# Interaction kernel: both matmul stages in tiles of 64 rows by 32 columns

## What was changed

Stage 1 writes its 128 output rows in four column tiles of 32, so a unit is eight matmuls of 64 rows by 32 columns. Stage 2 is cut in two halves of 64 rows: eight matmuls of the same shape, the halves add into two PSUM banks, and a round is 32 steps (two units each) where a bank took 16; one copy then moves both banks. The selector has one column of ones. PSUM has eight banks, so the turns and the extra turn have no bank of their own any more: they take a place in the rotation of the three pairs. The first layer reads its five blocks of `z_sb` in the order 0, 1, 4, 2, 3. The rows of `W_top1` are laid out on the host to match.

```diff
...
 XSLOTS = 20
 TSLOTS = 3
 PSLOTS = 4
-ZUNITS = 32
-ZBANKS = NU // ZUNITS + 1
+STRIP = 32
+ROUND = 32
+ZBANKS = 2 * NB // ROUND + 1
 EXTRA = DENSE + FEATURES
 MLP_STEPS = ("h1 first", "h1 second", "h2", "y")
 
...
 
 
 ORDER = program_order()
-USERS = [e for e in ORDER if e[0] in ("unit", "mlp")]
+USERS = [e for e in ORDER if e[0] in ("unit", "mlp", "turn", "extra")]
 SLOT = {e: (n % TSLOTS, USERS[n - TSLOTS] if n >= TSLOTS else None) for n, e in enumerate(USERS)}
-
-
-def turned_before(event):
-
-
-    before = ORDER[:ORDER.index(event)]
-    return sum(e[0] == "turn" for e in before), sum(e[0] == "extra" for e in before)
 
 
 def program(nc, ids, dense, tables, kw, w1, w2, columns, y):
...
         h2_sb = sb("h2_sb", [P, H2 // P, CHUNK])
         y_sb = sb("y_sb", [1, CHUNK])
         ident = sb("ident", [P, P])
-        selector = sb("selector", [P, 62])
+        selector = sb("selector", [P, 2 * STRIP - 1])
         ids_sb = sb("ids_sb", [P, CHUNKS, FEATURES * TILES], I32)
         extra_sb = sb("extra_sb", [P, 2, TILES, P])
 
         ps_t = ctx.enter_context(nc.psum_tensor("ps_t", [P, 2 * TSLOTS, CHUNK], F32))
-        ps_z = ctx.enter_context(nc.psum_tensor("ps_z", [P, CHUNK], F32))
-        ps_x = ctx.enter_context(nc.psum_tensor("ps_x", [P, CHUNK], F32))
+        ps_z = ctx.enter_context(nc.psum_tensor("ps_z", [P, 2, CHUNK], F32))
 
         weights_in = sem("weights_in")
         k_in = [sem(f"k_in{s}") for s in range(KBLOCKS)]
...
                 if before[0] == "unit":
                     pe.wait_ge(product_ready, before[1] + 1)
                     return
+                if before[0] == "turn":
+                    pe.wait_ge(x_ready, before[1] + 1)
+                    return
+                if before[0] == "extra":
+                    pe.wait_ge(extra_copied, before[1] + 1)
+                    return
                 c, step = before[1]
                 if step == "h1 first":
                     pe.wait_ge(h1_ready, c * (H1 // P) + 2)
...
                 else:
                     pe.wait_ge(y_ready, c + 1)
 
-            def turn_bank_free(event):
-
-                turns, extras = turned_before(event)
-                if turns:
-                    pe.wait_ge(x_ready, turns)
-                if extras:
-                    pe.wait_ge(extra_copied, extras)
-
             def turn(n):
                 pe.wait_ge(gathered[n % GSLOTS], GATHERED * (n // GSLOTS + 1))
-                turn_bank_free(("turn", n))
+                psum_free(("turn", n))
+                slot = 2 * SLOT[("turn", n)][0]
                 for t in range(TILES):
-                    ins = pe.transpose(ps_x[:, t * P:(t + 1) * P], x_rows[:, n % GSLOTS, t, :], ident[:])
+                    ins = pe.transpose(ps_t[:, slot, t * P:(t + 1) * P], x_rows[:, n % GSLOTS, t, :], ident[:])
                 ins.then_inc(turned, 1)
 
             def turn_extra(c):
                 pe.wait_ge(dense_in[c % 2], 16 * (c // 2 + 1))
                 pe.wait_ge(z_summed, PAIRS * (c + 1))
-                turn_bank_free(("extra", c))
+                psum_free(("extra", c))
+                slot = 2 * SLOT[("extra", c)][0]
                 for t in range(TILES):
-                    ins = pe.transpose(ps_x[:, t * P:(t + 1) * P], extra_sb[:, c % 2, t, :], ident[:])
+                    ins = pe.transpose(ps_t[:, slot, t * P:(t + 1) * P], extra_sb[:, c % 2, t, :], ident[:])
                 ins.then_inc(extra_turned, 1)
 
             def stage1(u):
...
                     pe.wait_ge(k_in[at // KBLOCK], 16)
                 for g, left in enumerate(unit_lefts(at)):
                     rows = slice(g * D, (g + 1) * D)
-                    ins = pe.matmul(ps_t[:, 2 * slot + g, :], k_sb[rows, at, :],
-                                    x_sb[rows, (c * PAIRS + left // 2) % XSLOTS, :], start=True, stop=True)
+                    for lane in range(0, P, STRIP):
+                        ins = pe.matmul(ps_t[lane:lane + STRIP, 2 * slot + g, :], k_sb[rows, at, lane:lane + STRIP],
+                                        x_sb[rows, (c * PAIRS + left // 2) % XSLOTS, :], start=True, stop=True)
                 ins.then_inc(t_ready, 1)
 
             def stage2(n):
                 pe.wait_ge(product_ready, 2 * n + 2)
-                bank, at = divmod(2 * n, ZUNITS)
-                if at == 0 and bank:
-                    pe.wait_ge(z_copied, bank)
-                pair = at // 2
-                for k in range(4):
-                    ins = pe.matmul(ps_z[32 * k:32 * k + 32, :], selector[:, 30 - 2 * pair:62 - 2 * pair],
-                                    product[:, (2 * n + k // 2) % PSLOTS, k % 2, :],
-                                    start=(pair == 0), stop=(pair == ZUNITS // 2 - 1))
+                round_, at = divmod(n, ROUND)
+                if at == 0 and round_:
+                    pe.wait_ge(z_copied, round_)
+                for half in range(2):
+                    rows = slice(half * D, (half + 1) * D)
+                    for k in range(4):
+                        lanes = slice(STRIP * k, STRIP * (k + 1))
+                        ins = pe.matmul(ps_z[lanes, half, :], selector[rows, STRIP - 1 - at:2 * STRIP - 1 - at],
+                                        product[rows, (2 * n + k // 2) % PSLOTS, k % 2, :],
+                                        start=(at == 0), stop=(at == ROUND - 1))
                 ins.then_inc(sums_done, 1)
 
             def mlp(c, step):
...
                 if c == 0 and step == "h1 first":
                     pe.wait_ge(weights_in, WEIGHTS)
                 if step in ("h1 first", "h1 second"):
-                    order = (*range(ZBANKS - 2), ZBANKS - 1, ZBANKS - 2)
+                    order = (*range(ZBANKS - 3), ZBANKS - 1, ZBANKS - 3, ZBANKS - 2)
                     for bank in range(2):
                         n = bank + 2 * (step == "h1 second")
                         for k in order:
                             if n == 0 and k < ZBANKS - 1:
-                                pe.wait_ge(z_copied, c * (ZBANKS - 1) + k + 1)
+                                pe.wait_ge(z_copied, c * (NB // ROUND) + k // 2 + 1)
                             elif n == 0:
                                 pe.wait_ge(extra_copied, c + 1)
                             ins = pe.matmul(ps_t[:, slot + bank, :], w1_sb[:, k, n * P:(n + 1) * P],
...
                     ins.then_inc(y_summed, 1)
 
             pe.wait_ge(consts_set, 1)
-            pe.wait_ge(selector_set, 3)
+            pe.wait_ge(selector_set, 2)
             for what, n in ORDER:
                 if what == "turn":
                     turn(n)
...
             dve.memset(extra_sb[:], 0.0).then_inc(extra_cleared, 1)
             dve.memset(selector[:], 0.0).then_inc(selector_set, 1)
             dve.wait_ge(selector_set, 1)
-            dve.memset(selector[0:D, 30:31], 1.0).then_inc(selector_set, 1)
-            dve.memset(selector[D:P, 31:32], 1.0).then_inc(selector_set, 1)
+            dve.memset(selector[:, STRIP - 1:STRIP], 1.0).then_inc(selector_set, 1)
             dve.wait_ge(extra_cleared, 1)
             for what, n in ORDER:
                 if what == "sum z":
...
                 if n >= XSLOTS:
                     c, m = divmod(n - XSLOTS, PAIRS)
                     act.wait_ge(product_ready, c * NU + last_unit(m) + 1)
-                act.copy(x_sb[:, n % XSLOTS, :], ps_x[:]).then_inc(x_ready, 1)
-
-            def copy_z(bank):
-                c, k = divmod(bank, ZBANKS - 1)
-                act.wait_ge(sums_done, (bank + 1) * (ZUNITS // 2))
+                slot = 2 * SLOT[("turn", n)][0]
+                act.copy(x_sb[:, n % XSLOTS, :], ps_t[:, slot, :]).then_inc(x_ready, 1)
+
+            def copy_z(round_):
+                c, k = divmod(round_, NB // ROUND)
+                act.wait_ge(sums_done, (round_ + 1) * ROUND)
                 if c:
                     act.wait_ge(h1_summed, c * (H1 // P))
-                act.copy(z_sb[:, k, :], ps_z[:]).then_inc(z_copied, 1)
+                act.copy(z_sb[:, 2 * k:2 * k + 2, :], ps_z[:]).then_inc(z_copied, 1)
 
             def copy_extra(c):
                 act.wait_ge(extra_turned, c + 1)
                 if c:
                     act.wait_ge(h1_summed, c * (H1 // P))
-                act.copy(z_sb[:, ZBANKS - 1, :], ps_x[:]).then_inc(extra_copied, 1)
+                slot = 2 * SLOT[("extra", c)][0]
+                act.copy(z_sb[:, ZBANKS - 1, :], ps_t[:, slot, :]).then_inc(extra_copied, 1)
 
             def mlp(c, step):
                 slot = 2 * SLOT[("mlp", (c, step))][0]
...
             for what, n in ORDER:
                 if what == "turn":
                     copy_x(n)
-                elif what == "sum" and (n + 1) % (ZUNITS // 2) == 0:
-                    copy_z((n + 1) // (ZUNITS // 2) - 1)
+                elif what == "sum" and (n + 1) % ROUND == 0:
+                    copy_z((n + 1) // ROUND - 1)
                 elif what == "extra":
                     copy_extra(n)
```

(4 more changed lines are left out.)

## The program it belongs to

```python
e = stack([tbl_f[ids[:, f]] for f in range(32)], axis=1)      # 2048 x 32 x 64
z = sum(e, axis=-1)                                           # 2048 x 32
outer = einsum('bpd,pde,bpe->bp', e[:, II], kernels, e[:, JJ])  # 496 pairs i < j
h = concat([z, outer, dense_ctx], axis=1)                     # 2048 x 544
h = maximum(h @ W_top1 + b_top1, 0)                           # 512
h = maximum(h @ W_top2 + b_top2, 0)                           # 256
y = h @ W_top3
```

## The kernel as it stood

| what | before |
|---|---|
| median of the timed runs | 951.49 us |
| profiled execution | 951.74 us |
| its span | 949.5 us |
| mean granted TensorE clock | 0.993 |
| TensorE matmul (PE) busy | 905.9 us, 4608 records |
| TensorE weight load (PEld) busy | 288.8 us, 4608 records |
| VectorE (DVE) busy | 643.7 us |
| ScalarE (ACT) busy | 69.3 us |
| GpSimd (POOL) busy | 484.0 us |

### Profiler output for the unedited kernel

The page is one execution under the profiler, slowest core; times in us unless marked ns, Lnnn a source line. Parts: engine busy times, 40 slices in busy tenths (PEclk is TensorE's granted clock), DMA queues, the critical chain, the costliest instruction groups (busy, mean ns, idle before and its releaser), DMA issues.

```text
span 949.5 us, 11323 instructions
## 1 busy us (share of the span) xinstructions
PE 905.9 (95%) x4608; PEld 288.8 (30%) x4608; DVE 643.7 (68%) x580; ACT 69.3 (7%) x113; POOL 484.0 (51%) x518
## 2 busy tenths in 40 slices
PE   0479999999999999999999999999999999999999
PEld 0122233332333323332333333333233333232233
DVE  0257887887725888888743888888862688888850
ACT  0000000000011000000011000000011100000001
POOL 6777777777764653476453655357473561000000
PEclk9989999999999999999999999999999999999999
DMA  3222222251110110011110111001010010000000
GB/s 102 48 49 72 64 61 67 71 149 27 28 26 14 22 22 12 15 27 27 17 21 11 23 20 20 16 19 27 16 27 14 17 22 8 1 1 1 1 1 0
DMA packets 22475, 28.15 MB, mean 30 GB/s; under 512 B 10772, under 2 KB 11540, under 8 KB 22424
## 3 DMA queue, kind: packets, MB, share of 16 engines
q0 software_dynamic: 16384, 16.81, 9.7%
q1 hardware_dynamic: 6032, 10.62, 3.8%
q10 hardware_dynamic: 8, 0.01, 0.0%
HBM read 27.40 MB, written 0.01 MB: 29 GB/s over the span
## 4 chain that ended last, share of the span: by engine, by line
PE 91%; POOL 6%; issue 2%; DMA 0%; DVEq 0%; ACT 0%; POOLq 0%; DVE 0%
PE ps_t L273 50%; PE ps_z L284 26%; PE ps_t L303 7%; POOL x_rows L214 6%; PE ps_x L251 4%; PE ps_t L311 3%; PE ps_t L317 1%; DMA x_rows<-tbl,ids_sb 0%; PE ps_x L259 0%; DMA ids_sb<-ids 0%; DVEq L111 0%; ACT y_sb L418 0%; POOLq L209 0%; DVE product L360 0%
## 5 line engine op out<-in xcount | busy, mean ns | idle before, releaser
L360 DVE TENSOR_TENSOR product<-ps_t,x_sb 128x1024 f32<-128x1024 f32 x512 | 605.5, 1220 | 241.0 <-PE ps_t L273 240.9
L214 POOL DMA_INDIRECT x_rows<-tbl,ids_sb x512 | 483.3, 944 | 303.0 <-DVE extra_sb L344 151.9
L273 PE MATMUL ps_t<-x_sb,k_sb 64*128 64x512 f32 x2048 | 521.5, 624 | 0.7 <-ACT x_sb L382 0.7
L284 PE MATMUL ps_z<-product,selector 128*32 128x512 f32 x2048 | 274.1, 607 | 0.6 <-DVE product L360 0.6
L273 PEld LDWEIGHTS ps_t<-x_sb,k_sb 64*128 64x128 f32 x2048 | 175.6, 187 | 303.1 <-DVE product L360 157.5
L284 PEld LDWEIGHTS ps_z<-product,selector 128*32 128x32 f32 x2048 | 40.4, 108 | 196.3 <-issue 176.6
L251 PE MATMUL ps_x<-ident,x_rows 128*128 128x128 f32 x256 | 44.2, 298 | 40.1 <-DMA x_rows<-tbl,ids_sb 40.1
L382 ACT COPY x_sb<-ps_x 128x512 f32<-128x512 f32 x64 | 37.5, 586 | 609.0 <-PE ps_x L251 609.0
L303 PE MATMUL ps_t<-z_sb,w_sb 128*128 128x512 f32 x160 | 70.5, 597 | 0.0
L344 DVE TENSOR_REDUCE extra_sb<-x_rows 128x8 f32<-128x512 f32 x64 | 43.3, 677 | 34.3 <-DMA x_rows<-tbl,ids_sb 34.3
L251 PEld LDWEIGHTS ps_x<-ident,x_rows 128*128 128x128 f32 x256 | 28.2, 146 | 92.7 <-issue 60.2
(11 more groups left out here) (12 smaller groups left out, 5.0 us busy)
## 6 DMA issues: line engine op xcount, KB each, us to landing
k_sb<-kw SPq DMA_DIRECT2D x16, 512.0 KB, 3.8
x_rows<-tbl,ids_sb POOLq DMA_INDIRECT x512
w_sb<-w SPq DMA_DIRECT2D x1, 1280.0 KB, 8.4
w_sb<-w SPq DMA_DIRECT2D x1, 512.0 KB, 9.5
ids_sb<-ids SPq DMA_DIRECT2D x1, 192.0 KB, 4.8
extra_sb<-dense SPq DMA_DIRECT2D x4, 32.0 KB, 3.9
ids_sb<-ids SPq DMA_DIRECT2D x1, 64.0 KB, 1.9
y<-y_sb ACTq DMA_DIRECT2D x4, 2.0 KB
```

The costliest lines, as they stand in the source:

```text
L214: nc.gpsimd.indirect_dma_start(x_rows[:, n % GSLOTS, t, lanes:lanes + D], None, tables[f], bass.IndirectOffsetOnAxis(ap=ids_sb[:, c, at:at ...
L273: ins = pe.matmul(ps_t[:, 2 * slot + g, :], k_sb[rows, at, :], x_sb[rows, (c * PAIRS + left // 2) % XSLOTS, :], start=True, stop=True)
L284: ins = pe.matmul(ps_z[32 * k:32 * k + 32, :], selector[:, 30 - 2 * pair:62 - 2 * pair], product[:, (2 * n + k // 2) % PSLOTS, k % 2, :], ...
L360: dve.tensor_tensor(product[:, u % PSLOTS, :, :], ps_t[:, slot:slot + 2, :], right, ALU.mult).then_inc(product_ready, 1)
```

## Expected

TensorE was taken to bound the kernel where the change acts, with VectorE just behind. 951.5 - 85 (shape-change drains) + 10 (gathers 7, small waits 3) = 876 us, 862 to 905 in 8 of 10 cases.

## Timing with the edit

The kernel now needs 6.7% less time.

| | before | after |
|---|---|---|
| median of the timed runs | 951.48 us | 887.43 us (887.05 to 888.02) |
| ratio | | 0.9326, 95% interval 0.9311 to 0.934 |
| span of the profiled execution | 949.5 us | 885.0 us |
| TensorE matmul records | 4608 | 12800 |
| TensorE waits for gathers | 40.1 us, 7 times | 53.3 us, 13 times |

What follows compares the result with a forecast made beforehand.

Steps and rivals of the forecast that it cites:

- The 0.35 us per period: TensorE, stage 1 and selector sums: two tile-shape drains per 2.91 us period vanish with one shape; 243 x 0.35 = 85 us.
- a wave at 0.427 us: TensorE matmul spacing inside a run; four waves of stage 1 and two of the sums were worth 2.56 us.
- 10 us of costs: Set against the 85 us gain: about 7 us given back to gathers and 3 us for small waits.
- Shape changes around the turns stay: TensorE at the turns: tile-shape changes there remain; no size was given.
- 3 us for small waits at the turns' slots: Turns in rotating slots find the slot three users back already multiplied, or nearly; 3 us allowed.
- The gathers: First chunk: turns arrive 10 us apart with the gathers, TensorE begins to wait; gives back about 7 us.
- seven units and a turn, 9.6 us: First chunk on TensorE: this work would now take about 9.6 us, against turns 10 us apart with the gathers.
- The feared rival: TensorE can't keep up issuing: at 65 ns a pair, period 3.12 us, kernel near 1004 us; chance of slower 0.21.
- The wider copy: Copy of the two sum banks, about twice 0.59 us, hides behind two units of 1.7 us.

## Afterwards

### Why the prediction was right, and what was mis-sized in it

- **The main cause.** The kernel was predicted at 876 us from 951.5 and took 887.43; the direction and the range held. It is faster because TensorE no longer changes its tile shape between stage 1 and the selector sums. Before, two units took 1.92 us and the sums 0.99 to 1.00; after, with one shape, 1.72 and 0.86, six waves of 0.43 us without a gap. Neither half does it: stage 1 alone in 64 by 32 gave 941.17 us, the sums alone in it 957.39 us, both together 887.43. And with all tiles as they were, only sorted so that four units go before four units' sums, the kernel took 918.86 us. So it is the changes of shape that are paid. The width of the stage-1 tiles sets only a small part of the price: 0.04 us at each change into stage 1, the 10 us that stage 1 alone gained. The Trainium skill, page "TensorEngine Tiling (Array Packing)", section "Key Properties", says that a change of tiling mode drains the engine; the traces agree, with 0.14 to 0.20 us for each change into stage 1 or the sums, also where only the columns of a tile change (1.02 us for 0.86).

  The weight loads show where it is paid. Before, the first loads of the sums start together with their first matmul; after, a wave (0.43 us) ahead of it, under the last matmuls of stage 1:

```profile
...
862.40 0.16 PEld L284 LDWEIGHTS ps_z<-product,selector 128*32 128x32 f32 x8 [0.76 <-issue]
862.40 1.06 PE L284 MATMUL ps_z<-product,selector 128*32 128x512 f32 x8
...
706.60 0.15 PEld L280 LDWEIGHTS ps_z<-product,selector 64*32 64x32 f32 x8 [0.28 <-issue]
...
707.03 1.06 PE L280 MATMUL ps_z<-product,selector 64*32 64x512 f32 x16
...
```

  (The first two lines are before, timeline 860 to 870 us; the others after, 700 to 712 us. That the loads which are no longer hidden are the whole price was not isolated.)

- **The 0.35 us per period**, what two changes of shape cost, was right in size: 2.91 to 2.57 us is 0.34. (The prediction took a wave at 0.427 us; the traces show 0.43.) The prediction counted it 243 times, 85 us, and added 10 us of costs: 951.5 - 85 + 10 = 876. By kind of start it is 255 starts of the sums at 0.14 us and 282 starts of stage 1 at 0.20 us, 36 + 56 = 92 us, in the kernel before.

- **"Shape changes around the turns stay"** was said but got no price, and here is the largest miss. Stage 1 starts behind a turn, a network step or the extra turn 79 times, and behind each the two units take 1.88 us for 1.72: 79 x 0.16 = 13 us are still paid. Most turns stood between the sums and stage 1, where the old kernel changed shape anyway, and cost it 0.59 us; now such a turn costs 0.59 + 0.16. In its place the sum held 3 us for small waits at the turns' slots; the trace shows no more of these than before (TensorE waits 0.8 us for a product and 0.7 us for ScalarE's copy, 0.6 and 0.7 before). So 92 - 13 = 79 us should come out before the gathers are counted.

- **The gathers** were expected to give back about 7 us. They gave back twice that: TensorE waited 53.3 us for them, 40.1 before, 13.2 us more, and by the start of the twentieth turn (208.42 us, 212.04 before) the kernel had gained 3.6 us. GpSimd spends 1.25 us on each of the eight gathers of a turn, 10 us in all, as the next fence shows. The estimate set seven units and a turn, 9.6 us, against the 10 us of the gathers, without saying for how many turns. But the turns stand seven or six units apart, and a turn behind six follows after 8.47 us where nothing holds it (125.60 us, behind 117.13). From the ninth turn to the twentieth there are 74 units and 11 turns: 115.3 us before, some 103.5 at the new pace, some 110 for GpSimd's 88 gathers. So the gathers became the slower side up to the twentieth turn: 4.2 of the 13.2 us are waited up to the eighth turn, 9.0 behind it. With half of the gathers in the first 20 turns the old and the new tiles are 77.96 us apart (920.90 and 842.94) instead of 64.05: that is the 79 us of the count, less 1.1 us of waits that still differ. And 79 - 13.2 = 66 us is what the full kernel should have gained; it gained 64.05. Of the 2 us between, 1.6 are the clock behind the longest of the new waits (3.97 us, until 208.42 us): the mean granted clock is 0.66 between 208 and 213 us, part of it at the lower of the two levels, 1.2 GHz, and from this turn to the next 20.36 us pass, with half of the gathers 18.77.

The chain of waits after, 155 to 180 us (start, length, what), GpSimd's gathers alone and the gaps between them:

```profile
...
165.84 0.94 POOL x_rows L207
166.78 0.30 issue
167.09 0.95 POOL x_rows L207
168.03 0.02 issue
168.06 0.02 POOLq L202
168.07 0.26 issue
168.34 0.95 POOL x_rows L207
...
```

- **Partly luck.** The two costs set against the gain were 13 us for the turns and some 15 for the gathers, 28 where the sum had 10. That the forecast is off by 11 us and not by 18 is due to the gain, which was counted 7 us too low (85 for 92).

- **The feared rival**, that TensorE can't issue 48 pairs of weight load and matmul per period and the kernel ends near 1004 us, did not come: 48 pairs run in 2.57 us, one every 54 ns, without a gap. With four times the records in stage 1 alone, the kernel got faster (941.17 us), not slower.

- **The wider copy** of two sum banks takes 1.01 us (0.59 for one) and nothing waits for it in the trace, as expected.

### What to carry to other kernels

When two kinds of matmul take turns on tiles of different shape, price each change of shape from the chain of waits, here 0.14 to 0.20 us, and count them: give both one shape, or, if that can't be had, run more of one kind before the other. Changing one of the two stages alone gained 10 us or lost 6, where both gained 64. After it, every other operation that goes in between (a turn, a network step) costs a change of its own, also where it stood at a change that was paid anyway before. And a gain in the bounding engine is given back where a slower supplier sets the pace: here the gathers took 14 of 78 us at the start, 12 as waits and nearly all of the rest as a lower clock behind one of them.

### What was not expected of the hardware

- The shape change costs 0.16 us even when only the column width of a tile changes (64 by 128 to 64 by 32); the sums took 1.02 us behind it and 0.86 us without it. A wide stage 1 costs 0.04 us more at its start than a narrow one (1.92 and 1.88 us), with weight loads of 187 and 107 ns.
- Eight tiles at once stream as fast as two or four: a wave of eight is 0.43 us, like a single 128 by 128 matmul record of the network (0.44 us). Eight weight loads of 107 ns begin so close together that they take 0.15 us in all, wave after wave at 0.43 us; the timeline after, 700 to 712 us:

```profile
...
702.42 0.15 PEld L267 LDWEIGHTS ps_t<-x_sb,k_sb 64*32 64x32 f32 x8 [0.28 <-issue]
...
702.85 0.15 PEld L267 LDWEIGHTS ps_t<-x_sb,k_sb 64*32 64x32 f32 x8 [0.28 <-issue]
...
```
